# Attention loop: the query projection waits for the rotary passes that read its bank, and stands behind the transposes

## The edit

The wait of the query projection names the two rotary products that read bank 6 instead of their sum, and in the loop the transposes of block n-2 move from the end of the iteration to the place ahead of the query projection.

```diff
@@ q_proj(h, t)
             if n == 0:
                 te.wait_ge(a_v, 12)
             else:
-                te.wait_ge(v_q, n)
+                te.wait_ge(v_rA, 12 + n)
+                te.wait_ge(v_rB, 2 * (12 + n))
@@ the loop over n
             scores(n, 0)
             scores(n, 1)
+            if n >= 2:
+                o_transpose(n - 2)
             if h < 15:
                 q_proj(h + 1, b)
             scores(n, 2)
             if n >= 1:
                 attend(n - 1)
-            if n >= 2:
-                o_transpose(n - 2)
         attend(31)
```

## What the kernel has to compute

```python
x = x + 0.5 * ffn(layernorm(x))
# attention: 16 query heads, 4 key/value heads, D = 128, blocks of W = 512 tokens
q = rope(x @ wq.T); k = rope(x @ wk.T); v = x @ wv.T
scores = 20 * tanh(q @ [k_prev_block, k_block].T / sqrt(D) / 20)   # masked to the window
out = softmax(scores) @ [v_prev_block, v_block]
x = x + out @ wo.T
x = x + 0.5 * ffn(layernorm(x))
```

## Where the time went without the edit

| | before |
|---|---|
| time, median of 3 runs | 4261.21 us (4259.6 to 4262.19) |
| profiled execution: its time, its span | 4263.53 us, 4262.0 us |
| spans of the 8 cores | 4251.0 to 4262.0 us |
| PE busy | 3977.6 us, 93% |
| DVE, ACT, POOL busy | 47%, 27%, 10% |
| PE busy, the 32 query projections (L646, 512 matmuls) | 128.7 us |
| idle of PE ahead of them, ended by DVE qT (L1192) | 39.7 us, 31 times |

### Profiler output for the unedited kernel

The page is one execution under the profiler, slowest core; times in us unless marked ns, Lnnn a source line. Parts: engine busy times, 40 slices in busy tenths (PEclk is TensorE's granted clock), DMA queues, the critical chain, the costliest instruction groups (busy, mean ns, idle before and its releaser), DMA issues.

```text
span 4262.0 us, 51219 instructions; the slowest of 8 cores (4251.0 to 4262.0 us)
## 1 busy us (share of the span) xinstructions
PE 3977.6 (93%) x19646; PEld 1901.8 (45%) x19646; DVE 1984.4 (47%) x2694; ACT 1161.9 (27%) x1049; POOL 405.8 (10%) x273
## 2 busy tenths in 40 slices
PE   4799999999999999999988688886999999999999
PEld 1344444444444444444433344432444444444444
DVE  5655555555455554555599766515222222221111
ACT  4334423444334343234432146511000000000000
POOL 2100000000000000000066521173000000000000
PEclk8899999999999999999999899897999999999999
DMA  6144564436854468444578631260222222123332
GB/s 219 60 149 147 168 219 148 144 129 207 296 167 129 144 192 297 166 146 148 176 234 265 208 119 60 78 229 30 80 79 71 78 79 78 71 99 111 117 108 70
DMA packets 94510, 609.10 MB, mean 143 GB/s; under 512 B 9920, under 2 KB 10176, under 8 KB 30656
## 3 DMA queue, kind: packets, MB, share of 16 engines
q1 hardware_dynamic: 94272, 605.83, 42.7%
HBM read 438.02 MB, written 167.77 MB: 142 GB/s over the span
## 4 chain that ended last, share of the span: by engine, by line
PE 84%; DVE 7%; issue 6%; POOL 2%; ACT 1%; DMA 1%; DVEq 0%; SPq 0%; POOLq 0%; ACTq 0%
PE pp L532 31%; PE pp L755 20%; PE pp L543 12%; PE pp L782 10%; PE pp L508 4%; PE pp L646 3%; PE pp L721 1%; DVE part L1087 1%; POOL sxx L1388 1%; DVE qT L1192 1%; DVE xn L1027 1%; DVE part L1081 1%; DVE rtB L1189 1%; DVE rtA L1187 1%; DVE a L1039 0%
## 5 line engine op out<-in xcount | busy, mean ns | idle before, releaser
L532 PE MATMUL pp<-xn,wh 128*128 128x512 bf16 x6048 | 1320.9, 380 | 16.3 <-DVE wh L1049 16.3
L532 PEld LDWEIGHTS pp<-xn,wh 128*128 128x128 bf16 x6048 | 592.8, 98 | 720.6 <-issue 23.4
L755 PE MATMUL pp<-xn,wh 128*128 128x512 bf16 x4032 | 870.7, 379 | 0.0
L543 PE MATMUL pp<-hbuf,wh 128*128 128x512 bf16 x3072 | 682.3, 384 | 37.1 <-DVE part L1081 37.1
L755 PEld LDWEIGHTS pp<-xn,wh 128*128 128x128 bf16 x4032 | 394.6, 98 | 476.1 <-issue 0.8
L543 PEld LDWEIGHTS pp<-hbuf,wh 128*128 128x128 bf16 x3072 | 303.3, 99 | 405.1 <-issue 58.8
L829 ACT ACTIVATE a<-raw 128x2048 bf16<-128x2048 f32 x192 | 365.0, 1901 | 322.6 <-DVE wh L1049 322.6
L1057 DVE TENSOR_TENSOR hbuf<-gb,pp 128x512 bf16<-128x512 bf16 x192 | 131.5, 685 | 589.0 <-ACT gb L849 589.0
L835 ACT ACTIVATE wh<-raw 128x2048 bf16<-128x2048 f32 x192 | 364.7, 1900 | 6.3 <-PE pp L527 6.3
L849 ACT ACTIVATE gb<-pp 128x512 bf16<-128x512 f32 x192 | 114.4, 597 | 886.1 <-PE pp L532 882.3
L982 ACT ACTIVATE gb<-pp 128x512 bf16<-128x512 f32 x128 | 76.5, 598 | 800.0 <-PE pp L755 793.7
(11 more groups left out here) (135 smaller groups left out, 2728.2 us busy)
## 6 DMA issues: line engine op xcount, KB each, us to landing
raw<-wgu SPq DMA_DIRECT2D x128, 1024.0 KB, 8.0
cache<-wh SPq DMA_DIRECT2D x96, 1024.0 KB, 10.4
wh<-cache SPq DMA_DIRECT2D x96, 1024.0 KB, 4.8
part<-part SPq DMA_DIRECT2D x48, 1536.0 KB, 8.6
raw<-wp SPq DMA_DIRECT2D x64, 1024.0 KB, 8.2
raw<-wat SPq DMA_DIRECT2D x40, 1024.0 KB, 8.1
xst<-x_feat SPq DMA_DIRECT2D x6, 2048.0 KB, 15.5
xres<-x_feat SPq DMA_DIRECT2D x8, 1536.0 KB, 10.2
```

Source lines behind the costliest of these rows:

```text
L532: li = te.matmul(bank(b + a), w[:, i, 128 * a:128 * a + 128], xn[:, t, i, :], start=(i == 0), stop=(i == 15))
L543: li = te.matmul(bank(b), wh[u % 4][:, i, 128 * a:128 * a + 128], hbuf[:, i, t, :], start=(i == 0), stop=(i == 15))
L755: li = te.matmul(bank(b + a), wh[v % 4][:, i, 128 * a:128 * a + 128], xn3[:, i, 512 * t:512 * t + 512], start=(i == 0), stop=(i == 15))
```

## Forecast, written ahead of the run

The prediction took a serial ring between TensorE and VectorE to pace the attention loop. Later starts of 44 us plus 24 us of clock loss minus 1 gave 67 us more, so 4328 us, range 4296 to 4350.

## On the chip

Change in run time: +1.8%.

The changed kernel takes 4340.05 us (median) against 4261.7 us before: ratio 1.0184, 95% interval 1.0161 to 1.0207, some 78 us slower. The profiled execution of after took 4338.45 us and has a span of 4336.9 us on core 0. Some executions of nearly all these kernels were disturbed on one die or both and ran longer; the times and ranges in this text are those of undisturbed ones, only the two medians above count one disturbed execution each (the table ahead, without it, has 4261.21 us).

A forecast was written before the change was run, and what follows sets the result against it.

The forecast's parts named there:

- The direction: Whole kernel: forecast slower with chance 0.93, faster 0.04, within 0.2% 0.03.
- the mechanism: Attention loop: transposes ahead of the projection need VectorE's normalising and bank 7 eviction, done after its rotary passes that iteration.
- the loss of clock: Projections behind longer gaps: up to 21 more could each lose 1.69 us, 35 us in all; 24 us counted.
- The later start: Query projection in the attention loop: starts near 2593.67 instead of 2592.09, 1.6 us later in 28 iterations, about 44 us.
- What closes the ring: Transposes ahead of the projection: wait for normalising of block n-1 and, last, eviction of block n-2, ending at 2593.28.
- a gap of 2.23 us that had done no harm: TensorE before the change: this gap was not followed by a slow projection, whereas one of 2.11 us was.
- the discount: Slow projections in the loop: 24 us counted out of a possible 35 us.
- the prediction's own sum: Whole kernel: 44 + 24 - 1 = 67 us, so 4328 us; 4340 with all the clock loss, 4304 without any.
- The granted clock of 0.58: Slow projection of 5.30 us behind a 2.11 us gap: clock said to be near the 1.2 GHz level.
- The shorter rotary wait: Projection's wait without qT: ends 0.8 us earlier, a gain counted in only two early iterations.
- The way to a faster kernel: Transposes find their inputs ready, only the shorter rotary wait counts: 30 x 0.8 = 24 us less, 4237 us; faster 0.04.

## Looking back

### Why the prediction was right, and where its sum was off

The forecast was 4328 us, between 4296 and 4350; the kernel took 4340 us, 78 us more than the 4261.7 before. The direction, the mechanism and the range held; one term of the sum, the loss of clock, was too small.

The main cause: the transposes, moved ahead of the query projection, wait for two things that VectorE does only after the rotary passes of the same iteration, the normalising of their block and the copy that empties bank 7. So the two engines form a ring: in each iteration TensorE waits for nearly all that VectorE does in it, and VectorE for TensorE's scores and projection; and the longer idle time brings the low clock with it. In the profile the idle time of TensorE in the attention loop went from 39.7 us ahead of the projection to 73.3 us ahead of the transposes. With the order changed and the old wait kept, the kernel took 4338.9 to 4341.5 us, the same as with the whole change. With the transposes left in the same place but one block later, and bank 7 emptied before the rotary passes, so that both inputs were ready, it took 4219.6 to 4238.2 us.

Point by point:

- The later start. It was said that the projection would start 1.6 us later in 28 iterations, 44 us. The loop grew by 79.7 us, of which 43.2 are later starts. These are net of some 2.4 us that the starts gained ahead of the first transposes, where 1.6 were forecast. With matmuls that only fill the gap, so that the clock stayed up, the plain iteration took 8.60 us instead of 6.93, 1.67 more. Right.
- What closes the ring. The copy out of bank 7 was named as the last of the two inputs. It is: it ended 27 of the 28 waits. But the normalising ends only a third of a microsecond earlier, and either of the two alone is enough to keep the loss. With a later block, which makes only the normalising early, the kernel took 4332 to 4334 us; with the copy alone early, 4331 to 4372 us. My expectation, ahead of that run, that the later block would be enough was wrong, since I had not asked of the copy, too, in which iteration it is done.
- The clock. It was said that up to 21 more projections could each lose 1.69 us, 35 us in all, and 24 us were counted; a gap of 2.23 us that had done no harm was named, but nothing was worked out for the discount. That discount is the term that was mis-sized: 36.5 us were measured on the slowest cores. All 28 projections behind transposes took 4.9 to 6.3 us. Of these, 22 had taken 3.61 us before (21 were forecast) and lost 35.8 us; the six beside the GpSimd casts, with gaps of 3.56 us, had been slow already and lost 2.0 us more, three of them with 6.3 us and three with 4.9 to 5.1; the first four projections gained 1.3 us. With the whole loss counted the prediction's own sum came to 4340 us, which is what was measured. Which of the old projections were slow was in part the luck of the core: the prediction went by core 7 with eight, while core 3 had three in the same execution. The granted clock of 0.58 that it gave was that of another slow projection than the one it named, also of 5.30 us, so nothing hangs on it. Sixteen idle-filling matmuls in each iteration kept the granted clock at 1.00 over the four iterations read, brought every projection of the core read back to 3.61 us and the kernel to 4292.5 us, 47 us below the changed kernel. That shows that the gap, not the transposes or VectorE, makes them slow. It gives back more than the 36.5 us because it also spares the slow projections that the kernel before already had.
- The Trainium skill, "TensorE: Matmul & The Clock Gate", section "HAM oscillation — how this bites in real kernels", describes this pattern: waits between groups of matmuls let the clock fall again and again, and each group then pays for it. The trace agrees on the pattern: over the 28 iterations with transposes the mean granted clock was 0.82, against 0.95 before. It differs in the length of the waits: those of the page are DMA waits of some 3 to 5 us, and here waits of 2.3 us for VectorE, in every iteration, were enough.
- The shorter rotary wait. It was said to be worth 0.8 us in only two early iterations. With the new order that is nearly so: the waits ahead of the first three projections that have one were 4.1 us with it and 6.6 us without it, 2.5 us less. With this wait alone, and the transposes where they were, the kernel took 4217.4 us, 44 us faster than before.
- The way to a faster kernel was priced at 24 us less, if the inputs were found ready. The condition did not hold here; where it was made to hold, by the shorter wait alone, the gain was 44, and with the transposes moved and both of their inputs made early it was up to 42. Of the 44 us no more than 24 were forecast: the price had left out the iterations beside the casts, where the qT sum takes 1.93 us instead of 0.69 and the gap of 2.11 us had also cost clock: four iterations went from 30.65 to 24.9 us, and 4 x 0.8 is only 3.2 of those 5.7.

The size of the change comes thus: 43.2 us of later starts and 36.5 us of clock make up the 79.7 us by which the loop grew. The shorter wait, worth 44 us by itself, hardly counts once the transposes stand ahead of it.

### What to carry to other kernels

Before an operation is moved up in an in-order stream, list all that it waits for, its inputs and the bank or buffer that it writes, and for each ask in which iteration, and at which place in it, the other engine does it; whatever stands behind it now waits for that too. Count a gap that a reordering opens ahead of a large group of matmuls twice, once as idle time and once as the clock that may fall behind it; where some such gaps in the old trace were followed by slow matmuls, and the new order has one in every iteration, take the full price, as it was paid here. Look at more than one core for this: the same gaps had left three slow projections on one core and eight on another. Where a wait has two late inputs, making one early does not clear the other, so the experiment must make both early.

### What the runs showed of the hardware

The low clock can come late. In the gap of the iteration shown, 2605.5 to 2607.8 us of the changed kernel, the granted clock was 1.00, and in the first microsecond of the projection 0.94; it was 0.50 from 2609.4 to 2612.4, when TensorE had been back at work for 1.6 us. In 13 of the 28 iterations of core 0 it was so, and the transposes behind the gap took 0.38 or 0.39 us. In the other 15, among them all behind a gap of 3.56 us beside the casts, the clock fell in the gap or during the transposes, and they took 0.47 to 0.59 us:

```profile
2596.51 0.58 PE L693 MATMUL pp<-idns,onrm 128*128 128x128 bf16 x4 [3.56 <-DVE oT L1216]
```

So the slow matmuls need not be the first ones behind the gap, and idle time and its price can stand apart on the timeline.

One gap by itself decided nothing. In the kernel before, the six gaps of 2.11 us, some 30 us apart, were each followed by a slow projection on cores 1, 5, 6 and 7, and only one of the six was on core 3. In the changed kernel the first transposes stood behind a gap of 3.23 us, and the projection after them took 5.30 us on core 0 and 3.61 us on cores 5, 6 and 7; behind the 27 gaps of 2.26 to 3.57 us that followed, one in every iteration of some 10 to 12 us, all projections of these cores were slow. Gaps of 2.1 to 3.4 us in every iteration, with the copy out of bank 7 made early, did the same. Gaps of 0.87 us every 6.93 us, and of at most 1.5 us every 8.6 to 9.8 us, were never followed by a slow projection. What tells these apart was not tried.

Beside the two GpSimd casts the qT sum took 1.93 us instead of 0.69, while the rotary passes, which read a PSUM bank, kept their 0.69 us:

```profile
2590.76 3.73 POOL L1333 CAST wh<-raw 128x2048 bf16<-128x2048 f32 x2 [37.91 <-PE pp L647]
...
2593.10 1.93 DVE L1193 TENSOR_TENSOR qT<-rtA,rtB 128x512 bf16<-128x512 f32 x1
```

The casts end at 2594.49 and the sum at 2595.03, 0.54 us later. The Trainium skill, "SBUF — State Buffer", section "SBUF: two separate sides", says that VectorE and GpSimd share a pair of ports that one of them holds for a whole instruction, where VectorE reads two inputs from SBUF and the GpSimd instruction reads SBUF too. The trace agrees with it (the sum, which began beside a running cast, did not end before the casts did), but no run here took the casts away.
